# Local attention: a new order of calls on each engine, and the first half of four tiles neither scored nor normalised

## The chip, the cores and the metric

The kernel runs on the 8 cores of one Trainium2 chip. Every core works on its own 512 tokens of one of two sequences; nothing passes between the cores. The metric is the device time of the slowest core in microseconds, as the median of several executions.

## The reference

The program is one block with two parts. The first is a gated recurrence over 2048 tokens; the change does not touch it. The second is a stack of six layers on a width of 128, each of them a local attention and a feed-forward layer, both with a residual:

```
for i in range(DEPTH):                                  # 6 layers
    x = attn_layer(shift_tokens(x), Wqkv[i], q_scale[i], k_scale[i], Wo[i]) + x
    x = ffn_layer(shift_tokens(x), ln_g[i], ln_b[i], W1[i], b1[i], W2[i], b2[i]) + x

def attn_layer(x, Wqkv, qs, ksc, Wo):                   # 16 heads of 64
    q, k, v = split(x @ Wqkv); q = l2norm(q) * qs; k = l2norm(k) * ksc
    q, k = rotated by position (cos, sin, scale)
    out = local_attention(q, k, v)      # windows of 32; keys of this window and the one before
    return out @ Wo
```

Inside local attention the scores of 32 queries against 64 keys get a mask and a softmax and weigh 64 values.

## The kernel before

**Tiles.** After the recurrence each core holds a region of 768 tokens, 256 of them ahead of its own 512, because each layer looks back 34 tokens. A layer works on tiles of 128 tokens. Layer l needs results only from token START[l] on (86, 120, 154, 188, 222, 256), so it begins with tile KEY_TILE[l] (0, 0, 0, 1, 1, 1). That makes N = 33 tiles in a row over the six layers; one of them (the first of layer 2) gives only keys and values, the other 32 attend (ATTENDS). The feed-forward layer goes over pairs of tiles: 17 parts (PARTS) of up to 256 tokens, each woven into the iteration after its last tile (WOVEN). In what follows an iteration is **woven** if it carries such a part, and **plain** if not; they mostly alternate.

**One iteration.** The order of the work is written out by hand: each engine has a loop over i in which every step is called for a tile at a fixed distance from i. The steps of tile j, with the engine and the line that the profile shows:

- POOL: `tokens` copies the shifted tokens into xs (L2018 to L2020); `table` scales the rotary tables (L2029); `add_q` and `add_k` add the two halves of the rotation, qr += t2 (L2035) and kr += t3 (L2039); `probabilities` multiplies the exponentials with the reciprocal sums (L2045).
- PE: `queries`, `keys`, `values` (L2061, four matmuls of 512 columns each; queries and keys share the banks QK0, values the banks S0); `turn_q`, `turn_k`, the transposes of qr and kr (L2086; turn_q into S0, turn_k into O0); `similar`, the scores of half f (L2111, into S0 + f); `turn_p` (L2123); `outputs` (L2136); `mixed`, the product with Wo (L2146); for a part `ff_sum` (L2154), `ff_in` (L2165), `ff_out` (L2173).
- ACT: `squares` (L2206), `norms`, three small operations on rn (L2211 to L2213), `turned_q` (L2221), `key_halo` (L2227), `turned_k` (L2233), `values` (L2240), `softmax` of half f (L2247), `turned_p` (L2255), `outputs` (L2264); for a part `ff_values` (L2273 to L2279), `ff_squares` (L2291), `ff_rstd` (L2296 to L2298, with a table load), `ff_shift` (L2286), `ff_gelu` (L2306, and a table load L2309 behind the last).
- DVE: `query_parts` and `key_parts`, the products with the tables (L2342 to L2344), `square_sums` k = 0 for the queries and 1 for the keys (L2383), `query_norm` and `key_norm`, qr and kr times rn (L2360), `masked` (L2389), `from_maximum` (L2398, L2399), `sums` (L2406, L2407), `add_output` (L2414); for a part `ff_center` (L2420), `ff_normed` (L2426), `ff_hidden` (L2432), `ff_residual` (L2439).
- SP: shifts the values by one window within vs, two DMAs behind each `values` of ACT (L1994, L1996), and loads the next layer's weights.

Semaphores count the steps; a tile's query_norm waits for `rnorm` (norms on ACT) and `q_added` (add_q on POOL), key_norm for `k_added`, turn_q for `rotq` (query_norm) and `v_in` (the bank S0 emptied by values on ACT), queries of the next tile for `k_parts`, and tokens(j) for `v_mm` of tile j - 2 and for `xa_ready` of the parts of the layer before that reach its columns. Each engine works strictly in its written order, so a step that waits holds all that is written behind it.

Of the kernel before, what the change touches and what calls it, by code (L numbers as in the profile page):

```python
# [14 lines left out]
P = 128  # L15
# [137 lines left out]
def adaln_block(nc, a, out):  # L153

    with ExitStack() as top:
# [19 lines left out]
        with ExitStack() as attn:  # L175
            s.h = sbuf(nc, attn, "attn_in", [P, REGION])
            s.y = sbuf(nc, attn, "recurrent_out", [P, REGION])
            R, FF = a["L0_attn_Wu1"].shape[1], a["L0_attn_Wff1"].shape[1]
            s.wu1 = sbuf(nc, attn, "gate_wu1", [P, R])
            s.wu2 = sbuf(nc, attn, "gate_wu2", [R, P])  # L180
            s.gate_vecs = sbuf(nc, attn, "gate_vectors", [P, 3])
            s.gate = sbuf(nc, attn, "output_gate", [P, REGION])
            s.wff = sbuf(nc, attn, "gate_wff13", [P, 2, FF])
            s.wff2 = sbuf(nc, attn, "gate_wff2", [P, FF // P, P])
            with ExitStack() as conv:
                s.conv = sbuf(nc, conv, "conv_out", [P, STREAM])
# [20 lines left out]
            s.kt = sbuf(nc, attn, "kt", [P, PAIRS, HALO + TILE])  # L207
            s.pt = sbuf(nc, attn, "pt", [P, PAIRS, 4, 2, WIN])
# [1506 lines left out]
def gate_and_ff(nc, s):  # L1715
# [9 lines left out]
    with ExitStack() as c:  # L1725
# [12 lines left out]
        with nc.Block() as block:  # L1738
# [7 lines left out]
            @block.gpsimd  # L1746
            def _(pool):


                own = Link(pool, q["pool"])  # L1750
                own(pool.memset(s.xa[:, 0:XPAD + FIRST], 0.0))
                own(pool.memset(s.xb[:, 0:XPAD], 0.0))
                own(pool.memset(s.vs[0:HALO, 0, 1, :], 0.0))
                own(pool.memset(s.qt[:], 0.0))
                own(pool.memset(s.kt[:], 0.0))
                own(pool.memset(s.pt[:], 0.0))
                for k, value in enumerate((-1e-24, 2.0 ** 20 * 1e-24, 10 * float(np.log(2.0)))):
                    own(pool.memset(s.biases[:, k:k + 1], value))
# [144 lines left out]
def windowed_layers(nc, s, out):  # L1903
# [19 lines left out]

    PARTS = [(l, max(lo, START[l]), lo + 2 * TILE, BASE[l] + lo // TILE + 1 - KEY_TILE[l])
# [9 lines left out]
    with ExitStack() as c:  # L1934
# [6 lines left out]
        tabs, masks, xb, vs, qt, kt, pt, biases = s.tabs, s.masks, s.xb, s.vs, s.qt, s.kt, s.pt, s.biases  # L1941
# [12 lines left out]
        pr = sb("pr", [P, PAIRS, 2, 2 * WIN])  # L1954
        rs = sb("rs", [P, 2 * PAIRS])
        bias_of = {"floor": biases[:, 0:1], "floor20": biases[:, 1:2], "ten_octaves": biases[:, 2:3]}
# [19 lines left out]
        ssq_to = lambda j, k: before(j + 1) + j + 1 if k else before(j + 1) + max(j, 0)  # L1976

# [8 lines left out]
        with nc.Block() as block:  # L1986
# [21 lines left out]
            def _(pool):  # L2008
# [32 lines left out]
                def probabilities(j):  # L2041
                    if ATTENDS[j]:
                        pool.wait_ge(q["sums"], before(j) + 1)
                        prh = pr[:].rearrange("p m f j -> p (m f) j")
                        pool.tensor_tensor(prh, prh, rs[:].unsqueeze(2).broadcast_to([P, 2 * PAIRS, 64]), ALU.mult)\  # L2045
# [3 lines left out]
                for i in range(-1, N + 2):  # L2049
                    tile(add_q, i - 1)  # L2050
                    tile(tokens, i)
                    tile(add_k, i - 1)
                    tile(probabilities, i - 2)
                    tile(table, i + 1)

            @block.tensor
            def _(pe):
# [21 lines left out]
                def values(j):  # L2079
                    past(pe, "v_in", j)  # L2080
                    past(pe, "s1_in", 2 * before(j + 1))
# [20 lines left out]
                def similar(j, f):  # L2102
                    if not ATTENDS[j]:
                        return
                    if f == 0:
# [21 lines left out]
                def outputs(j):  # L2127
                    if not ATTENDS[j]:
                        return
                    pe.wait_ge(q["pt_in"], 4 * before(j) + 4)  # L2130
                    pe.wait_ge(q["v_in"], j + 1)
                    pe.wait_ge(q["v_shifted"], 32 * j + 16)
                    for k in range(2):
                        for m in range(PAIRS):
                            for e in range(2):
                                ins = pe.matmul(ps[HALF[e], O0 + k, 64 * m:64 * m + 64],  # L2136
                                                vs[:, j % 2, 1 - k, DH * (2 * m + e):DH * (2 * m + e) + DH],
                                                pt[:, m, 2 * k + e].rearrange("p f i -> p (f i)"), start=True, stop=True)
                        ins.then_inc(q["o_mm"], 1)
# [57 lines left out]
            def _(act):  # L2197
# [17 lines left out]
                def turned_q(j):  # L2215
                    if not ATTENDS[j]:
                        return
                    past(act, "sim", 2 * before(j))
# [5 lines left out]
                def key_halo(j):  # L2224
                    past(act, "sim", 2 * before(j))
# [16 lines left out]
                def softmax(j, f):  # L2242
                    if not ATTENDS[j]:
                        return
                    past(act, "pt_mm", 2 * before(j))
                    act.wait_ge(q["smax"], 2 * before(j) + f + 1)
# [65 lines left out]
                for i in range(-2, N + 1):  # L2312
# [7 lines left out]
                    ff(ff_shift, i)  # L2320
                    tile(turned_p, i, 1)
                    ff(ff_gelu, i, 0)
                    tile(turned_p, i, 0)
                    ff(ff_gelu, i, 1)
                    tile(squares, i + 2, 1)
                    tile(outputs, i, 0)
                    ff(ff_gelu, i, 2)
                    tile(outputs, i, 1)
                    tile(values, i + 1)
                    tile(softmax, i + 1, 0)  # L2330
                    tile(norms, i + 2)
                    tile(key_halo, i + 2)

            @block.vector
            def _(dve):
# [49 lines left out]
                def masked(j, f):  # L2385
                    if ATTENDS[j]:
                        past(dve, "exp", 2 * before(j) - 1 + f)
                        dve.wait_ge(q["sim"], 2 * before(j) + f + 1)
# [4 lines left out]
                def from_maximum(j):  # L2393
                    if not ATTENDS[j]:
                        return
                    for f in range(2):
                        dve.wait_ge(q["s1_in"], 2 * before(j) + f + 1)
                        own(dve.tensor_reduce(mx[:, f, :], s1[:, f], AX_X, ALU.max))  # L2398
                        dve.tensor_tensor(s1[:, f], s1[:, f], mx[:, f, :].unsqueeze(2).broadcast_to([P, PAIRS, 64]),  # L2399
                                          ALU.subtract).then_inc(q["smax"], 1)  # L2400

                def sums(j):
                    if ATTENDS[j]:
                        dve.wait_ge(q["exp"], 2 * before(j) + 2)
                        past(dve, "p_ready", before(j))
                        own(dve.tensor_reduce(rs[:], pr[:].rearrange("p m f j -> p (m f) j"), AX_X, ALU.add))  # L2406
                        dve.reciprocal(rs[:], rs[:]).then_inc(q["sums"], 1)  # L2407
# [36 lines left out]
                for i in range(-2, N + 2):  # L2444
                    tile(add_output, i - 1)
                    tile(query_norm, i + 1)
# [108 lines left out]
```

## Time and profile before

| what | us |
|---|---|
| median of 3 runs | 1538.46 (1537.98 to 1540.59) |
| the profiled execution | 1530.04 |
| its span on the slowest core (core 0) | 1528.2 |
| spans of the 8 cores | 1517.8 to 1528.2 |
| first matmul of the six layers | at 812.3 |
| busy: PE, DVE, ACT, POOL | 1200.3, 1161.8, 907.2, 706.1 |

The page of the profile gives busy times of whole engines. Where work is handed round between four engines several times in an iteration, the timeline of one iteration says more: a row has its start, its duration, the engine, the line of the kernel, what it writes and reads, how many instructions are merged in it, and in brackets how long the engine was idle ahead of it and which instruction ended the wait.

### The profile page before, as it was taken

Reading aid. Unit: us, or ns where it says so; the run is one execution under the profiler, and the core shown is the slowest. Engines: PE = TensorE matmul, PEld = TensorE weight load, DVE = VectorE, ACT = ScalarE, POOL = GpSimd, SP = SyncE. Lnnn points to the kernel's source line nnn. Section 1 sums busy time; section 2 is a strip of 40 time slices with the busy share of each in tenths; the row PEclk is TensorE's granted clock in tenths of the full one; section 3 lists DMA queues with packets and bytes.
Section 4 is the critical chain, followed back from the end, with each engine's and each line's share of the span. In section 5 each row is a group of like instructions: output and inputs, shape, how many; then the busy total and the mean of one; then the engine's idle time right before and its main releaser. Section 6 shows DMA issues by size and latency. Waiting matters only on the chain. (4 is left out here: it accounts for less than half of the span.)

```text
span 1528.2 us, 54246 instructions; the slowest of 8 cores (1517.8 to 1528.2 us)
## 1 busy us (share of the span) xinstructions
PE 1200.3 (79%) x22822; PEld 889.1 (58%) x22822; DVE 1161.8 (76%) x2979; ACT 907.2 (59%) x1849; POOL 706.1 (46%) x687
## 2 busy tenths in 40 slices
PE   4145788888888889897775788888788888888885
PEld 2034666666666677776542566666466565666663
DVE  5578989999899888663354888887778888888861
ACT  4245555555566666463242577777667777777762
POOL 0326666676667776664113444333433344333420
PEclk9566878777698989798876999999999999999996
DMA  2200000000000000000032011210120031211100
GB/s 55 62 1 2 4 3 4 4 4 4 3 4 4 4 4 5 3 5 4 4 104 73 26 29 29 74 57 29 57 74 20 24 102 29 90 40 29 29 15 21
DMA packets 23363, 43.17 MB, mean 28 GB/s; under 512 B 4849, under 2 KB 15537, under 8 KB 22354
## 3 DMA queue, kind: packets, MB, share of 16 engines
q1 hardware_dynamic: 23122, 39.71, 8.9%
q8 instruction: 181, 2.97, 0.8%
q14 instruction: 60, 0.49, 0.1%
HBM read 22.27 MB, written 0.26 MB: 15 GB/s over the span
## 5 line engine op out<-in xcount | busy, mean ns | idle before, releaser
L2061 PE MATMUL ps<-layer_wqkv,xs 128*128 128x512 f32 x392 | 194.3, 620 | 15.2 <-POOL xs L2020 5.8
L1460 DVE TENSOR_TENSOR_SCAN ps<-small_consts,ps 128x64 f32<-128x64 f32 x512 | 150.0, 293 | 22.9 <-DVE rc_resets L1414 0.9
L547 POOL TENSOR_TENSOR rc_state_decayed<-rc_state,rc_p 128x256 f32<-128x256 f32 x128 | 91.2, 713 | 89.9 <-DVE rc_state L1475 88.8
L2111 PE MATMUL ps<-kt,qt 128*64 128x64 f32 x2048 | 84.4, 244 | 56.4 <-ACT kt L2233 56.4
L2045 POOL TENSOR_TENSOR pr<-pr,rs 128x1024 f32<-128x1024 f32 x32 | 60.9, 1902 | 141.7 <-DVE rs L2407 141.7
L2018 POOL COPY xs<-xa 64x160 f32<-64x160 f32 x33 | 10.2, 309 | 241.9 <-PE ps L2061 184.2
L1447 DVE TENSOR_TENSOR ps<-rc_thresholds,ps 128x60 f32<-128x60 f32 x512 | 113.0, 221 | 10.5
L2111 PEld LDWEIGHTS ps<-kt,qt 128*64 128x64 f32 x2048 | 76.1, 156 | 71.3 <-issue 71.3
L2061 PEld LDWEIGHTS ps<-layer_wqkv,xs 128*128 128x128 f32 x392 | 70.4, 197 | 72.0 <-issue 69.6
L2255 ACT ACTIVATE pt<-ps 64x512 f32<-64x512 f32 x128 | 75.5, 590 | 60.5 <-PE ps L2123 58.6
L789 PE MATMUL ps<-rc_ux,rc_kd_rows 32*64 32x128 f32 x1024 | 67.7, 334 | 30.5 <-DVE rc_ux L1469 28.4
L2206 ACT ACTIVATE squares<-ps 128x1024 f32<-128x1024 f32 x65 | 66.4, 1022 | 40.8 <-PE ps L2061 40.6
L2039 POOL TENSOR_TENSOR kr<-kr,k_parts 128x1024 f32<-128x1024 f32 x33 | 77.8, 2359 | 14.9 <-DVE k_parts L2344 12.4
L2035 POOL TENSOR_TENSOR qr<-qr,q_parts 128x1024 f32<-128x1024 f32 x32 | 77.3, 2416 | 14.6 <-DVE q_parts L2344 14.6
L2383 DVE TENSOR_REDUCE rn<-squares 128x16 f32<-128x1024 f32 x65 | 78.5, 1207 | 0.0
L2221 ACT ACTIVATE qt<-ps 64x1024 f32<-64x1024 f32 x64 | 65.2, 1019 | 20.8 <-PE ps L2086 19.3
L1475 DVE TENSOR_TENSOR rc_state<-rc_state_decayed,ps 128x256 f32<-128x256 f32 x128 | 53.0, 414 | 31.5 <-PE ps L789 30.1
L2136 PEld LDWEIGHTS ps<-pt,vs 128*64 128x64 f32 x2048 | 63.6, 140 | 18.9 <-ACT pt L2255 13.5
L2360 DVE TENSOR_TENSOR qr<-qr,rn 128x1024 f32<-128x1024 f32 x32 | 66.9, 2090 | 9.1 <-ACT rn L2213 9.1
L2136 PE MATMUL ps<-pt,vs 128*64 128x64 f32 x2048 | 68.0, 226 | 1.7 <-ACT pt L2255 1.7
L746 PE MATMUL ps<-conv_out,rc_w 128*128 128x128 f32 x304 | 58.8, 341 | 12.8 <-ACT rc_k_raw L1225 12.7
L1469 DVE TENSOR_TENSOR rc_ux<-ps,small_consts 128x128 f32<-128x128 f32 x128 | 36.4, 285 | 42.4 <-PE ps L780 41.8
(320 smaller groups left out, 3511.5 us busy)
## 6 DMA issues: line engine op xcount, KB each, us to landing
vs<-vs SPq DMA_DIRECT2D x33, 384.0 KB, 3.5
layer_wqkv<-in_wqkv SPq DMA_DIRECT2D x6, 1536.0 KB, 8.8
vs<-vs SPq DMA_DIRECT2D x32, 128.0 KB, 3.4
layer_wo_pairs<-in_wo SPq DMA_DIRECT2D x6, 512.0 KB, 9.2
layer_w<-in_w SPq DMA_DIRECT2D x6, 341.0 KB, 7.7
layer_w<-in_w SPq DMA_DIRECT2D x6, 192.0 KB, 6.5
x_stream<-in_x SPq DMA_DIRECT2D x4, 256.0 KB, 7.4
gate_wff<-in_L_attn_Wff SPq DMA_DIRECT2D x3, 256.0 KB, 3.6
```

The source lines that it names most:

```text
L547: return pool.tensor_tensor(out, x, y, ALU.mult)
L789: ins = pe.matmul(ps[HALF[k // 2], DS + k % 2, 0:2 * DK], kdx[QUAD[k], par, t, :], ux[QUAD[k]].rearrange("p m v -> p (m v)"), start=True, ...
L1447: dve.tensor_tensor(at_link(k)[:, :, :, 1:], of_block, at_link(k)[:, :, :, 0:1].broadcast_to([P, 2, 2, NTH]), ALU.is_gt).then_inc(q["above ...
L1460: dve.tensor_tensor_scan(links[:, to:to + SCAN], s.ratios, links[:, link(k):link(k) + SCAN], 0.0, ALU.mult, ALU.add).then_inc(q["resets"], 1)
L2035: pool.tensor_tensor(qr[:], qr[:], t2[:], ALU.add).then_inc(q["q_added"], 1)
L2039: pool.tensor_tensor(kr[:], kr[:], t3[:], ALU.add).then_inc(q["k_added"], 1)
L2061: ins = pe.matmul(ps[:, bank0 + m, :], xs[:, j % 2, HALO:HALO + TILE], wqkv[:, l % 2, col + 512 * m:col + 512 * m + 512], start=True, stop ...
L2111: ins = pe.matmul(ps[HALF[k], S0 + f, 64 * m:64 * m + 64], qt[:, m, n, :], kt[:, m, WIN * n:WIN * n + 2 * WIN], start=True, stop=True)
L2136: ins = pe.matmul(ps[HALF[e], O0 + k, 64 * m:64 * m + 64], vs[:, j % 2, 1 - k, DH * (2 * m + e):DH * (2 * m + e) + DH], pt[:, m, 2 * k + e ...
L2255: act.activation(pt[HALF[f], 4 * h:4 * h + 4, :, f, :].rearrange("p m n i -> p (m n) i"), ps[HALF[f], O0 + h, :].rearrange("p (n i) -> p n ...
L2360: return dve.tensor_tensor(heads(dst[:]), heads(dst[:]), rn[:, norm:norm + HEADS].unsqueeze(2).broadcast_to([P, HEADS, DH]), ALU.mult)
L2383: dve.tensor_reduce(dst, heads(sq[:, k, :]), AX_X, ALU.add).then_inc(q["ssq"], 1)
```

## The change

It has three parts. First, a new order of the calls in the loops. All loops run over the same range of i now, and the calls of ACT are written one iteration later, which by itself moves nothing; POOL's order is the same as before but for where its loop begins.

- PE: turn_q(i+1) stands ahead of ff_sum 0 and queries(i+2); outputs is two calls, with ff_in 2 between them.
- ACT: norms stands behind the second outputs and ahead of both softmax halves, values behind these; turned_q ahead of ff_squares and of squares k = 0.
- DVE: query_norm(i+2) stands at the end of the iteration, behind key_parts and ahead of ff_residual and the next add_output; square_sums k = 1 stands ahead of ff_hidden 2 and key_parts; from_maximum is one call for each half, with ff_hidden 0 between them.

Second, FIRST_HALF marks the attending tiles in which all results that a later step reads lie in the second 64 queries: the first tiles of layers 0, 1, 4 and 5. For these similar, masked, from_maximum and softmax run for f = 1 alone, and sums and probabilities touch only that half. Third, pr lives longer and is set to zero once in the stage before, so that the unscored half holds numbers.

```
+                own(pool.memset(s.pr[:], 0.0))
...
+    FIRST_HALF = [int(a and START[l] - 1 >= t * TILE + TILE // 2) for (l, t), a in zip(PLACE, ATTENDS)]
+    halves = lambda j: sum(2 - h for a, h in zip(ATTENDS[:max(j, 0)], FIRST_HALF) if a)
+    half = lambda j, f: halves(j) + f + 1 - FIRST_HALF[j]
+    has = lambda j, f: ATTENDS[j] and f >= FIRST_HALF[j]
...
+                        prh, r = pr[:].rearrange("p m f j -> p (m f) j"), rs[:]
+                        if FIRST_HALF[j]:
+                            prh, r = pr[:, :, 1, :], rs2[:, :, 1]
...
-                for i in range(-2, N + 1):
+                for i in range(FIRST, LAST):
+                    tile(turn_q, i + 1)
+                    ff(ff_sum, i, 0)
                     tile(queries, i + 2)
-                    ff(ff_sum, i, 0)
-                    tile(turn_q, i + 1)
                     tile(turn_k, i + 1)
...
-                    tile(outputs, i)
+                    tile(outputs, i, 0)
                     ff(ff_in, i, 2)
+                    tile(outputs, i, 1)
                     tile(values, i + 1)
...
+                for i in range(FIRST, LAST):
+                    ff(ff_shift, i - 1)
+                    tile(turned_p, i - 1, 1)
+                    ff(ff_gelu, i - 1, 0)
+                    tile(turned_p, i - 1, 0)
+                    ff(ff_gelu, i - 1, 1)
+                    tile(squares, i + 1, 1)
+                    tile(outputs, i - 1, 0)
+                    ff(ff_gelu, i - 1, 2)
+                    tile(outputs, i - 1, 1)
+                    tile(norms, i + 1)
+                    tile(softmax, i, 0)
                     tile(softmax, i, 1)
+                    tile(values, i)
+                    tile(key_halo, i + 1)
                     ff(ff_values, i)
+                    tile(turned_q, i + 1)
+                    ff(ff_squares, i)
                     tile(squares, i + 2, 0)
-                    ff(ff_squares, i)
-                    tile(turned_q, i + 1)
                     tile(turned_k, i + 1)
                     ff(ff_rstd, i)
...
                     tile(add_output, i - 1)
-                    tile(query_norm, i + 1)
                     ff(ff_center, i)
                     tile(key_norm, i + 1)
                     tile(sums, i)
...
                     tile(masked, i + 1, 1)
+                    tile(from_maximum, i + 1, 0)
                     ff(ff_hidden, i, 0)
-                    tile(from_maximum, i + 1)
+                    tile(from_maximum, i + 1, 1)
                     ff(ff_hidden, i, 1)
+                    tile(square_sums, i + 2, 1)
+                    ff(ff_hidden, i, 2)
                     tile(key_parts, i + 2)
-                    ff(ff_hidden, i, 2)
-                    tile(square_sums, i + 2, 1)
+                    tile(query_norm, i + 2)
                     ff(ff_residual, i)
```

## Rows read from the trace of the kernel before

**Rows 1.** Busy time by engine over a plain and a woven iteration.

```profile
core 0: us, PE busy (x) PEld busy (x) DVE busy (x) ACT busy (x) POOL busy (x), PEclk, DMA share, GB/s
1264.00:1305.00 41.00, 34.27 (x384) 24.80 (x383) 35.14 (x44) 30.02 (x49) 16.34 (x15) 1.00 0.09 27
```

**Rows 2.** Timeline, the hand-over from tile to tile behind a plain iteration.

```profile
1303.16 1.21 DVE L2383 TENSOR_REDUCE rn<-squares 128x16 f32<-128x1024 f32 x1
...
1303.64 1.03 ACT L2240 ACTIVATE vs<-ps 128x1024 f32<-128x1024 f32 x1 [1.25 <-PE ps L2061]
1303.74 0.31 POOL L2018 COPY xs<-xa 64x160 f32<-64x160 f32 x1 [6.20 <-PE ps L2061]
...
1304.56 0.62 ACT L2247 ACTIVATE pr<-s 128x512 f32<-128x512 f32 x1
...
1304.78 2.36 POOL L2039 TENSOR_TENSOR kr<-kr,k_parts 128x1024 f32<-128x1024 f32 x1
...
1305.78 0.32 ACT L2213 ACTIVATE rn<-rn,norm_biases 128x32 f32<-128x32 f32 x1
...
1306.13 2.08 DVE L2360 TENSOR_TENSOR qr<-qr,rn 128x1024 f32<-128x1024 f32 x1 [0.42 <-ACT rn L2213]
...
1308.36 1.06 PE L2086 MATMUL ps<-small_consts,qr 128*128 128x128 f32 x8
```

**Rows 3.** One source line: query_norm, durations in ns min/median/max.

```profile
L2360 DVE TENSOR_TENSOR qr<-qr,rn x32: 1224/2082/3142, 828.8 to 1469.4; 128x1024 f32<-128x1024 f32 x32
```

**Rows 4.** Timeline, behind a woven iteration.

```profile
1286.55 2.35 POOL L2039 TENSOR_TENSOR kr<-kr,k_parts 128x1024 f32<-128x1024 f32 x1 [0.18 <-POOL xs L2020]
...
1286.85 3.14 DVE L2360 TENSOR_TENSOR qr<-qr,rn 128x1024 f32<-128x1024 f32 x1
```

**Rows 5.** Timeline, the plain iteration: first transpose of tile i+1, then DVE.

```profile
1289.91 1.21 DVE L2360 TENSOR_TENSOR kr<-kr,rn 128x1024 f32<-128x1024 f32 x1
1290.13 1.06 PE L2086 MATMUL ps<-small_consts,qr 128*128 128x128 f32 x8 [1.72 <-DVE qr L2360]
...
1297.48 0.69 DVE L2389 TENSOR_TENSOR s<-ps,masks 128x512 f32<-128x512 f32 x1 [0.95 <-PE ps L2111]
1298.09 0.68 DVE L2398 TENSOR_REDUCE mx<-s 128x8 f32<-128x512 f32 x1
1298.80 0.69 DVE L2399 TENSOR_TENSOR s<-s,mx 128x512 f32<-128x512 f32 x1
```

**Rows 6.** Timeline, the woven iteration: key_norm, the second inner step, its end.

```profile
1308.88 1.22 DVE L2360 TENSOR_TENSOR kr<-kr,rn 128x1024 f32<-128x1024 f32 x1
...
1317.38 0.48 DVE L2432 SCALAR_TENSOR_TENSOR hid<-ps,layer_vectors,gel 128x256 f32<-128x256 f32 x1 [0.58 <-ACT gel L2306]
...
1318.74 1.03 PE L2165 MATMUL ps<-ff_values,layer_w 128*128 128x256 f32 x4
...
1321.22 1.22 DVE L2342 TENSOR_TENSOR kr<-ps,tab 128x1024 f32<-128x1024 f32 x1 [0.33 <-ACT squares L2206]
...
1323.33 1.28 ACT L2309 ACT_TABLE_LOAD   x1
1323.56 0.47 DVE L2432 SCALAR_TENSOR_TENSOR hid<-ps,layer_vectors,gel 85x256 f32<-85x256 f32 x1
...
1331.03 1.06 PE L2086 MATMUL ps<-small_consts,qr 128*128 128x128 f32 x8 [1.47 <-DVE qr L2360]
```

**Rows 7.** Timeline, the start of the layers: POOL begins while query_norm runs.

```profile
828.82 1.35 DVE L2360 TENSOR_TENSOR qr<-qr,rn 128x1024 f32<-128x1024 f32 x1 [1.10 <-ACT rn L2213]
829.04 1.72 POOL L2029 TENSOR_TENSOR tab<-rotary_tables,layer_qk_scales 128x256 f32<-128x256 f32 x1
```

**Rows 8.** Who waited for whom, 900 to 1528 us: engine line <- releaser, total, times, longest.

```profile
POOL xs L2018 <- DVE xa L2439: 57.7, 6, 9.7
```

**Rows 9.** One source line: add_output, one in each iteration that has one.

```profile
L2414 DVE TENSOR_TENSOR xb<-xa,ps x32: 289/290/292, 865.1 to 1505.2; 128x128 f32<-128x128 f32 x32
```

**Rows 10.** Timeline: POOL's first instruction of the layers.

```profile
810.50 0.72 POOL L2029 TENSOR_TENSOR tab<-rotary_tables,layer_qk_scales 128x256 f32<-128x256 f32 x1 [22.24 <-remote]
```

More of the change, by code:

```diff
@@ L207, in adaln_block @@
             s.kt = sbuf(nc, attn, "kt", [P, PAIRS, HALO + TILE])
+            s.pr = sbuf(nc, attn, "pr", [P, PAIRS, 2, 2 * WIN])
             s.pt = sbuf(nc, attn, "pt", [P, PAIRS, 4, 2, WIN])
@@ L1953, in windowed_layers @@
         mx = sb("mx", [P, 2, PAIRS])
[L1954 removed]
         rs = sb("rs", [P, 2 * PAIRS])
+        rs2 = rs[:].rearrange("p (m f) -> p m f", f=2)
         bias_of = {"floor": biases[:, 0:1], "floor20": biases[:, 1:2], "ten_octaves": biases[:, 2:3]}
@@ L1976, in windowed_layers @@
         ssq_to = lambda j, k: before(j + 1) + j + 1 if k else before(j + 1) + max(j, 0)
+        FIRST, LAST = -5, N + 4
         def tile(step, j, *more):
@@ L2080, in values @@
                     past(pe, "v_in", j)
-                    past(pe, "s1_in", 2 * before(j + 1))
+                    past(pe, "s1_in", halves(j + 1))
                     projected(j, 2 * INNER, 2, S0).then_inc(q["v_mm"], 1)
@@ L2102, in similar @@
                 def similar(j, f):
-                    if not ATTENDS[j]:
+                    if not has(j, f):
                         return
-                    if f == 0:
+                    if f == FIRST_HALF[j]:
                         pe.wait_ge(q["qt_in"], 2 * before(j) + 2)
@@ L2125, in turn_p, with outputs @@
                     ins.then_inc(q["pt_mm"], 1)
-                def outputs(j):
+                def outputs(j, k):
                     if not ATTENDS[j]:
                         return
[L2130 to L2139, printed above, removed]
+                    if k == 0:
+                        pe.wait_ge(q["pt_in"], 4 * before(j) + 4)
+                        pe.wait_ge(q["v_in"], j + 1)
+                        pe.wait_ge(q["v_shifted"], 32 * j + 16)
+                    for m in range(PAIRS):
+                        for e in range(2):
+                            ins = pe.matmul(ps[HALF[e], O0 + k, 64 * m:64 * m + 64],
+                                            vs[:, j % 2, 1 - k, DH * (2 * m + e):DH * (2 * m + e) + DH],
+                                            pt[:, m, 2 * k + e].rearrange("p f i -> p (f i)"), start=True, stop=True)
+                    ins.then_inc(q["o_mm"], 1)
                 def mixed(j):
@@ L2217, in turned_q @@
                         return
-                    past(act, "sim", 2 * before(j))
+                    past(act, "sim", halves(j))
                     act.wait_ge(q["q_t"], before(j) + 1)
@@ L2224, in key_halo @@
                 def key_halo(j):
-                    past(act, "sim", 2 * before(j))
+                    past(act, "sim", halves(j))
                     past(act, "kt_in", j)
@@ L2242, in softmax @@
                 def softmax(j, f):
-                    if not ATTENDS[j]:
+                    if not has(j, f):
                         return
                     past(act, "pt_mm", 2 * before(j))
-                    act.wait_ge(q["smax"], 2 * before(j) + f + 1)
+                    act.wait_ge(q["smax"], half(j, f))
                     act.activation(pr[:, :, f, :], s1[:, f, :, :], ACT.Exp, scale=DH ** 0.5).then_inc(q["exp"], 1)
@@ L2311, in _ @@
                 act.preload_act_table_set(LN_EXP)
-                for i in range(-2, N + 1):
+                for i in range(FIRST, LAST):
+                    ff(ff_shift, i - 1)
[9 more added lines that the diff above has]
+                    tile(softmax, i, 0)
                     tile(softmax, i, 1)
+                    tile(values, i)
+                    tile(key_halo, i + 1)
                     ff(ff_values, i)
+                    tile(turned_q, i + 1)
+                    ff(ff_squares, i)
                     tile(squares, i + 2, 0)
-                    ff(ff_squares, i)
-                    tile(turned_q, i + 1)
                     tile(turned_k, i + 1)
                     ff(ff_rstd, i)
[L2320 to L2332, printed above, removed]
             @block.vector
@@ L2385, in masked @@
                 def masked(j, f):
-                    if ATTENDS[j]:
-                        past(dve, "exp", 2 * before(j) - 1 + f)
-                        dve.wait_ge(q["sim"], 2 * before(j) + f + 1)
+                    if has(j, f):
+                        past(dve, "exp", halves(j) - 1 + f)
+                        dve.wait_ge(q["sim"], half(j, f))
                         dve.tensor_tensor(s1[:, f], ps[:, S0 + f, :].rearrange("p (m j) -> p m j", j=64),
@@ L2391, in masked, with from_maximum @@
                            .then_inc(q["s1_in"], 1)
-                def from_maximum(j):
-                    if not ATTENDS[j]:
+                def from_maximum(j, f):
+                    if not has(j, f):
                         return
[L2396 to L2400, printed above, removed]
+                    dve.wait_ge(q["s1_in"], half(j, f))
+                    own(dve.tensor_reduce(mx[:, f, :], s1[:, f], AX_X, ALU.max))
+                    dve.tensor_tensor(s1[:, f], s1[:, f], mx[:, f, :].unsqueeze(2).broadcast_to([P, PAIRS, 64]),
+                                      ALU.subtract).then_inc(q["smax"], 1)
                 def sums(j):
                     if ATTENDS[j]:
-                        dve.wait_ge(q["exp"], 2 * before(j) + 2)
+                        dve.wait_ge(q["exp"], halves(j + 1))
                         past(dve, "p_ready", before(j))
-                        own(dve.tensor_reduce(rs[:], pr[:].rearrange("p m f j -> p (m f) j"), AX_X, ALU.add))
-                        dve.reciprocal(rs[:], rs[:]).then_inc(q["sums"], 1)
+                        if FIRST_HALF[j]:
+                            own(dve.tensor_reduce(rs2[:, :, 1], pr[:, :, 1, :], AX_X, ALU.add))
+                            dve.reciprocal(rs2[:, :, 1], rs2[:, :, 1]).then_inc(q["sums"], 1)
+                        else:
+                            own(dve.tensor_reduce(rs[:], pr[:].rearrange("p m f j -> p (m f) j"), AX_X, ALU.add))
+                            dve.reciprocal(rs[:], rs[:]).then_inc(q["sums"], 1)
                 def add_output(j):
@@ L2443, in _ @@
                 dve.wait_ge(s.tabs_in, 32)
-                for i in range(-2, N + 2):
+                for i in range(FIRST, LAST):
                     tile(add_output, i - 1)
-                    tile(query_norm, i + 1)
                     ff(ff_center, i)
```

12 lines of the change are left out of this document (5 added, 7 removed).

## The prediction

> **What bounds the kernel now.** I read the windows of the layers first, then the waits, then the timeline of two neighbouring iterations. The recurrence ahead of the layers is untouched, so all that can move lies behind 810 us [rows 10] of the 1528.2. add_output marks the iterations: 32 of them from 865.1 to 1505.2, so 31 intervals of 20.6 us in the mean [rows 9]. Over a plain and a woven iteration, 41 us, DVE is busy for 35.1, PE for 34.3, ACT for 30.0, at the full clock of 2.4 GHz (granted clock 1.00) [rows 1]. No engine is full: the time is set by a loop of hand-overs, in which DVE has the least room.
>
> The loop's costliest place is between two tiles [rows 2]. values of PE ends at 1303.6; ACT empties the bank (1.03), does a softmax half, then the three steps of norms, over at 1306.10. query_norm starts at 1306.13 and should take 1.22, its minimum [rows 3], but takes 2.08. The reader is to see why: POOL's add_k began at 1304.78 and ends at 1307.14, and query_norm ends 1.07 behind that. Behind a woven iteration it is worse: add_k from 1286.55 to 1288.90, query_norm from 1286.85 for 3.14, so it again ends 1.09 behind add_k [rows 4]. The two engines do not run two such operations at once, and the later one stands still. The median of the 32 is 2.08, the longest 3.14 [rows 3]. Only when query_norm is done can turn_q start (1308.36), and until then queries of the tile after have already been computed, but nothing that leads to the scores.
>
> **The change part by part.** I lay out a plain and a woven iteration, with t = 0 at the end of key_parts, all durations from rows.
>
> *Who comes first at the lock.* norms now stands right behind the second outputs of ACT. From the last outputs matmul, ACT needs 0.6 for its copy (an estimate, by the softmax of 512 columns, 0.62) and 1.05 for norms (1305.05 to 1306.10 in rows 2): rn is ready 1.7 later. PE meanwhile does values, 1.9, and then POOL copies tokens for 1.04 (1303.74 to 1304.78) [rows 2]: add_k can begin 2.9 later at the earliest. So rn is ready 1.2 ahead of add_k. In a woven iteration the last gelu is followed by a table load of 1.28 [rows 6] before the outputs copy; rn is then ready 2.95 behind gelu, key_parts ends 0.4 + 2.33 = 2.75 behind it, and add_k can begin about 3.5 behind it. query_norm starts within 0.2 of t = 0 and first in both. It takes 1.3, and add_k waits.
> What that costs is shown once: at 828.82 query_norm was first, and POOL's table, 0.72 alone [rows 10], took 1.72 [rows 7]. I take the full 1.0 of waiting for add_k too: it ends at 1.3 + 2.3 = 3.6, and key_norm starts at 3.7. If add_k were not held (the other end), key_norm would start at 2.7. The Trainium skill (page SBUF — State Buffer, section "Who interferes with whom") has this as an exclusive lock: whoever issues first has the shared ports for the whole instruction, and the other is blocked, be it DVE or POOL. That speaks against the change, as an order cannot remove the collision; by that rule the sum is the one I make, and without it 1.0 an iteration better, some 30 us. The trace agrees, by the 1.72.
>
> *A plain iteration.* From key_norm (1289.91) to the end of key_parts (1303.16, where square_sums starts) are 13.25, of them 0.95 of waiting [rows 5, 2]; square_sums 1, 1.2, now lies inside. That is 12.3 + 1.2 + 3.7 = 17.2 if DVE waits for nothing else. Does it? v_in: ACT does norms, both softmax halves (1.2) and values (1.03) behind the outputs, and is done at t = 1.3; turn_q 1.4 to 2.5, queries to 4.3, turned_q (2.06) to 4.6, squares of the queries to 5.6; query_parts wants them at 3.7 + 2.5 = 6.2. Kept. turn_k follows key_norm at 5.0, turned_k ends at 7.2, similar 0 at 8.4; masked wants it at 9.7. Kept. Behind it the squares of the keys come 0.1 late. So 17.3.
>
> *A woven iteration.* DVE has 0.7, 1.3 and 0.4 more (normed, three hidden, residual), the last in the shade of add_k. key_norm at 3.7; it, sums, query_parts, normed, square_sums 0, both masked, the first maximum and the first hidden take 9.5 by the starts of the same rows, so this is done at 13.2. Then a chain through three engines: ff_in 1.03, gelu 0.47, squares 1.03 (a copy of the size of values), square_sums 1.2, hidden 0.4, key_parts 2.33, and 0.4 of hand-overs: 13.2 + 6.9 = 20.1. The old one has the same chain and shows it as waits of 0.58 and 0.33 [rows 6]. v_in and PE (ff_out and mixed) are later here, at t = 2.3, so turn_q goes to 2.4, and squares of the queries to 6.6: query_parts of the plain iteration behind it starts 0.4 late.
>
> *Sum of a pair:* 17.3 + 0.4 + 20.1 = 37.8, against 1331.03 - 1290.13 = 40.9 before [rows 5, 6]. That is 3.1 less, and with 15 pairs 46.5.
> *What is given back:* residual now waits behind query_norm. In six iterations tokens waits for that residual (57.7 us, 6 times [rows 8]); there tokens runs 1.7 to 2.7 and add_k 2.8 to 5.1, key_norm starts at 5.2 and, after the 0.4 above, 1.1 is lost: 6.6.
> *The halves:* masked 0.61, the maximum and its subtraction 1.3 [rows 5] and half of sums 0.6 make 2.5 of DVE in each of 4 tiles, 10 at most. But turn_p waits for the probabilities of the tile before and the squares of the keys come when they came, so I take 0.3 for three and 1.5 for tile 0, where nothing else runs: 2.4. Nothing to 10 are the ends.
> *At nothing:* the memset of pr; POOL is idle for 22.24 ahead of the layers [rows 10]; were that gone, it would cost its own length, near 1 us. POOL's order and SP's queue are unmoved; the DMAs of vs start some 1.5 behind the old place relative to values, and outputs of that tile is over 8 us away. The split of outputs lets ff_in 2 start 1.0 sooner: in the chain already.
> Together 46.5 - 6.6 + 2.4 = 42.3, less 1 for hand-overs that I missed: 41. The profiled execution (1530.04, 1.8 more than its span) lies 8.4 below the median of 1538.46; I take 41 off both: 1489 and **1497**.
>
> **The rivals.**
> *A. Only the stall goes.* query_norm loses 27 us of stall (32 times a mean near 2.09, less 1.22), and the rest of the loop, now with values behind norms and two softmax halves, keeps its length: 1538.5 - 27 + 6.6 = 1518. For it: ACT is busy for 30 of 41 and has the longest row of steps in series. Against it: in my layout v_in has room in plain iterations.
> *B. DVE without add_k in its way,* as above, 30 better: 1467. Against it, rows 7.
> *C. Slower: add_k still wins.* If rn is ready behind the tokens copies, add_k goes first (0.15 to 2.5), query_norm ends at 3.6, and since turn_q now heads PE's iteration, it holds queries too: they run at 4.8 to 6.6, squares are ready at 8.0 and 8.4 in place of 6.2, and the pair takes 37.4 + 1.8 + 2.0 = 41.2. 15 times 0.3, with the 6.6, is 11: 1549. It decides when norms ends over 0.5 us (woven) or 1.2 us (plain) later than laid out. A single such iteration puts rn ahead again, which is against it.
> *D. No difference:* parts of A and of C cancel, and the calls' new order only changes which wait is seen: 1538.
>
> **How the numbers follow.** My forecast has 0.65, A 0.18, B 0.04, C 0.08, D 0.05. Faster by over 0.2% (about what a measurement can tell) is the first three, 0.87; slower is C, 0.08; 0.05 is left. The range reaches from 1480 (half of the way to a DVE that waits for nothing, 17.2 and 19.0 a pair, with the halves at their upper end) to 1522, which holds A with the halves at nothing. Outside are B, C, D and some of the tails, 0.2.
>
> **What would show it.** Right: query_norm at 1.2 to 1.4 in nearly all 32, and add_k at 3.3 in place of 2.36, starting behind it; turn_q to turn_q over a pair near 37.8; key_norm waiting for add_k; DVE's wait for rn gone; the six residual iterations about 1 longer. Wrong: query_norm still at 2 or more (C), the transposes waiting on values of ACT (A), add_k at 2.36 beside a short query_norm (B), or the layers' matmuls at 1.2 GHz for longer than before.

## The result, and the profile after

| | before | after |
|---|---|---|
| median of 6 runs each | 1538.22 us | 1513.24 us (1508.46 to 1517.20) |
| ratio, with 95% interval | | 0.9838 [0.9815, 0.9862] |
| profiled execution, its span | 1530.04, 1528.2 | 1514.09, 1512.3 |
| DVE busy, POOL busy (slowest core) | 1161.8, 706.1 | 1122.8, 727.4 |
| the layers: first to last query_norm, mean of the 8 cores | 636.3 | 613.6 |

The change is faster by 25.0 us, 1.6%, where 41 were forecast. The last line of the table comes from one row per core, of the kind in [rows 3] and in the first fence below: the time from the first start of query_norm to the last. It is the best measure of the layers, since the stretch ahead of them begins and ends at other times in every execution (the first query_norm at 819 to 836 us in the eight cores of this one), which drowns 3 us in the median. In some executions the cores of one die show a lower granted clock and are slower; the ratios and the medians below leave these out.

**Who comes first at the lock.** The spread of query_norm and of the three POOL operations ahead of it and behind, on core 0 of the kernel after (durations in ns, min/median/max, first and last start):

```profile
core 0 of [0, 1, 2, 3, 4, 5, 6, 7], span 1497.7 us
...
L2372 DVE TENSOR_TENSOR qr<-qr,rn x32: 1206/1216/1226, 824.3 to 1435.8; 128x1024 f32<-128x1024 f32 x32
...
L2048 POOL TENSOR_TENSOR kr<-kr,k_parts x33: 2351/2362/3267, 824.5 to 1436.0; 128x1024 f32<-128x1024 f32 x33
...
L2029 POOL TENSOR_TENSOR xs<-xs,core_columns x33: 187/189/1215, 808.4 to 1418.3; 64x1 f32<-64x1 f32 x33
```

The longest of 32 query_norms is now 1.23 us, where the median was 2.08 [rows 3]. The wait has gone to POOL, but not where I put it: add_k is at its 2.36 in the median. It is tokens that stands still, in 22 iterations on core 0, where add_k does in 4 (3.2 us and more). The timeline of core 0 behind a plain iteration, which answers to [rows 2]:

```profile
1280.01 0.32 POOL L2028 COPY xs<-xa 64x160 f32<-64x160 f32 x1
1280.30 1.21 DVE L2372 TENSOR_TENSOR qr<-qr,rn 128x1024 f32<-128x1024 f32 x1
1280.41 1.15 POOL L2029 TENSOR_TENSOR xs<-xs,core_columns 64x1 f32<-64x1 f32 x1
...
1281.64 2.36 POOL L2048 TENSOR_TENSOR kr<-kr,k_parts 128x1024 f32<-128x1024 f32 x1
1281.66 1.06 PE L2097 MATMUL ps<-small_consts,qr 128*128 128x128 f32 x8 [0.36 <-DVE qr L2372]
...
1284.11 1.23 DVE L2372 TENSOR_TENSOR kr<-kr,rn 128x1024 f32<-128x1024 f32 x1 [0.30 <-POOL kr L2048]
```

key_parts ends at 1280.38. query_norm starts without a wait for rn; the 64 single elements of tokens, 0.19 alone, take 1.15 and end where query_norm ends. add_k then starts at 1.26 and key_norm at 3.73, both as laid out (1.3 and 3.7), and turn_q is at 1.28 (1.4). An iteration in which tokens waits for the residual:

```profile
1260.23 1.23 DVE L2372 TENSOR_TENSOR qr<-qr,rn 128x1024 f32<-128x1024 f32 x1
1261.38 0.48 DVE L2454 SCALAR_TENSOR_TENSOR xa<-ps,layer_vectors,xb 128x256 f32<-128x256 f32 x1
1261.92 0.31 POOL L2027 COPY xs<-xa 64x160 f32<-64x160 f32 x1 [10.23 <-DVE xa L2454]
...
1262.78 1.04 PE L2097 MATMUL ps<-small_consts,qr 128*128 128x128 f32 x8
1262.96 2.35 POOL L2048 TENSOR_TENSOR kr<-kr,k_parts 128x1024 f32<-128x1024 f32 x1
...
1265.41 1.23 DVE L2372 TENSOR_TENSOR kr<-kr,rn 128x1024 f32<-128x1024 f32 x1 [2.14 <-POOL kr L2048]
```

key_parts ended at 1260.21, so key_norm stands at 5.20, the very place of the forecast, and DVE waits 2.14 for add_k. Six iterations are like this one, as POOL's wait for the residual shows (62.0 us, 6 times, from 900 us on; before: [rows 8]).

**The lengths.** From the end of one key_parts to the next, on core 0, most woven iterations take 19.9 to 20.1 (forecast 20.1; they run from 19.0 to 20.8), plain ones 17.75 (17.7 behind a woven one), a plain one behind a residual wait 18.82 (18.8). But six plain ones take 19.04 to 20.33. The second longest of them lies between the two timelines above, from 1260.21 to 1280.38, 20.17 long where 18.82 was due. Its PE rows show why:

```profile
1266.79 1.06 PE L2097 MATMUL ps<-small_consts,kr 128*128 128x128 f32 x8 [1.25 <-DVE kr L2372]
1270.09 1.11 PE L2134 MATMUL ps<-small_consts,pr 128*128 128x128 f32 x4 [2.24 <-POOL pr L2056]
1271.13 1.98 PE L2122 MATMUL ps<-kt,qt 128*64 128x64 f32 x32
1273.04 0.82 PE L2134 MATMUL ps<-small_consts,pr 128*128 128x128 f32 x4
```

Windows over two of these rows and the one behind them (length, PE's busy time and instructions, then the granted clock, the DMA share and GB/s):

```profile
1266.79:1267.85 1.06, 1.06 (x8) 1.00 0.00 0
...
1271.13:1273.10 1.97, 1.97 (x34) 0.50 0.03 8
1275.51:1277.50 1.99, 1.99 (x65) 1.00 0.00 0
```

PE stood idle for 1.25 us ahead of turn_k and for 2.24 behind it, and then the granted clock is 0.50, which is 1.2 GHz: the 32 score matmuls take 1.98. This is one of the tiles whose first half is skipped, and what is skipped is the work that PE would have done in those 2.24 us.

### The profile page after: what moved, and what is told of

Same layout as the page of the kernel before. It is cut to its first block and busy times, and to the rows that moved or that the text cites. A ratio compares the mean times of both kernels' runs of the same rounds, so it can differ in the third digit from the quotient of the medians.

```text
span 1512.3 us, 53968 instructions; the slowest of 8 cores (1497.7 to 1512.3 us)
## 1 busy us (share of the span) xinstructions
PE 1208.6 (80%) x22694; PEld 888.0 (59%) x22694; DVE 1122.8 (74%) x2967; ACT 904.4 (60%) x1845; POOL 727.4 (48%) x688
## 5 line engine op out<-in xcount | busy, mean ns | idle before, releaser
L2056 POOL TENSOR_TENSOR pr<-pr,rs 128x1024 f32<-128x1024 f32 (+1 forms) x32 | 57.5, 1796 | 101.0 <-DVE rs L2422 92.0
L2122 PE MATMUL ps<-kt,qt 128*64 128x64 f32 x1920 | 76.7, 239 | 30.9 <-ACT kt L2245 30.9
L2122 PEld LDWEIGHTS ps<-kt,qt 128*64 128x64 f32 x1920 | 69.0, 151 | 45.1 <-issue 45.1
L2048 POOL TENSOR_TENSOR kr<-kr,k_parts 128x1024 f32<-128x1024 f32 x33 | 81.3, 2462 | 17.1 <-DVE k_parts L2356 14.9
L2147 PE MATMUL ps<-pt,vs 128*64 128x64 f32 x2048 | 71.8, 227 | 2.7 <-ACT pt L2267 1.7
L2372 DVE TENSOR_TENSOR kr<-kr,rn 128x1024 f32<-128x1024 f32 x33 | 41.3, 1252 | 37.8 <-POOL kr L2048 37.1
L2157 PEld LDWEIGHTS ps<-ot,layer_wo_pairs 128*128 128x128 f32 x512 | 63.5, 196 | 9.2 <-issue 7.7
```

Of the source, the lines that this page charges most:

```text
L2048: pool.tensor_tensor(kr[:], kr[:], t3[:], ALU.add).then_inc(q["k_added"], 1)
L2122: ins = pe.matmul(ps[HALF[k], S0 + f, 64 * m:64 * m + 64], qt[:, m, n, :], kt[:, m, WIN * n:WIN * n + 2 * WIN], start=True, stop=True)
L2147: ins = pe.matmul(ps[HALF[e], O0 + k, 64 * m:64 * m + 64], vs[:, j % 2, 1 - k, DH * (2 * m + e):DH * (2 * m + e) + DH], pt[:, m, 2 * k + e ...
L2372: return dve.tensor_tensor(heads(dst[:]), heads(dst[:]), rn[:, norm:norm + HEADS].unsqueeze(2).broadcast_to([P, HEADS, DH]), ALU.mult)
```

## The experiments

Twelve runs followed, two of them repeats. Ratios are against the kernel before on the same chip; "layers" is the mean over the 8 cores from the first to the last query_norm, in one profiled execution of each. The intervals of the ratios, several microseconds wide, can't tell the first seven lines from each other. The layers part 608 to 610 from 614; the two lines of the order alone are themselves 2.1 apart, so less than that is not told apart.

| kernel | ratio, 95% interval | layers us |
|---|---|---|
| after | 0.9838 [0.9815, 0.9862] | 613.6 |
| after, again | 0.9869 [0.9819, 0.9919] | 613.9 |
| order_only | 0.9810 [0.9792, 0.9827] | 608.4 |
| order_again, the same | 0.9825 [0.9796, 0.9855] | 610.5 |
| half_first | 0.9836 [0.9795, 0.9877] | 607.9 |
| half_fill | 0.9816 [0.9786, 0.9846] | 609.3 |
| fill | 0.9841 [0.9819, 0.9862] | 614.4 |
| residual_first | 0.9899 [0.9874, 0.9925] | 621.0 |
| halves_only | 1.0013 [0.9984, 1.0042] | 635.4 |
| norms_early | 1.0077 [1.0046, 1.0108] | 647.1 |
| before_fill | 1.0156 [1.0136, 1.0175] | 661.5 |
| qnorm_late | 1.0323 [1.0294, 1.0352] | 688.0 |
| act_old | 1.0915 [1.0876, 1.0954] | 779.6 |

### The two parts, each alone

order_only is the kernel after with `FIRST_HALF = [0] * N`:

> The changed kernel with FIRST_HALF zero for all tiles: the new order alone, every tile scored and normalised whole. Theory (the order carries the gain, the halves next to nothing): 1512 to 1517 us, and the three plain iterations with a half tile, in which PE's scores ran at 1.2 GHz in the changed kernel, are no longer than before. Rival (the halves carry a part worth telling, 2.5 us of DVE in each of four tiles): 1519 to 1523 us.

Median 1506.4, below the 1512 to 1517 expected. halves_only is the kernel after with the loops of PE, ACT and DVE in their old order:

> The changed kernel with the old order of calls on PE, ACT and DVE: the halves alone. Theory (DVE waits on the squares of the keys anyway): 1535 to 1538 us, no difference that can be told but for 1.5 us at tile 0. Rival (DVE is the bound, so each half gives its 2.5 us): 1528 to 1530 us.

Median 1535.8: no difference, and the layers 0.9 us shorter. In the old order the three later half tiles do shorten their own iterations on core 0, from 20.26, 20.61 and 20.50 to 19.31, 19.45 and 19.45, but the woven iteration behind each becomes longer, from 20.3 or 20.4 to 21.2, 21.4 and 21.2. So the gain is the order's, and on top of it the halves cost 5.2 us of the layers (3.4 between the repeats). On core 0 of order_only the iteration that took 20.17 takes 18.83, and those of the two other later half tiles 17.86 and 18.82 in place of 19.04 and 20.01. PE's rows in the iteration that answers to the one above:

```profile
1265.81 1.06 PE L2097 MATMUL ps<-small_consts,kr 128*128 128x128 f32 x8 [1.26 <-DVE kr L2372]
1268.14 1.15 PE L2122 MATMUL ps<-kt,qt 128*64 128x64 f32 x32 [1.27 <-ACT kt L2245]
1269.22 0.66 PE L2134 MATMUL ps<-small_consts,pr 128*128 128x128 f32 x4
1269.81 1.15 PE L2122 MATMUL ps<-kt,qt 128*64 128x64 f32 x32
```

The idle time behind turn_k is 1.27, not 2.24, and both halves are scored at 2.4 GHz, done at 1270.96, 5.15 behind the start of turn_k; with one half skipped the other was done after 6.32 (1273.11). The other cores agree. Over the 8 cores of both runs of the kernel after, the iteration that was 19.04 takes 19.0 to 19.4 in all 16, and the other two take 19.98 or more in 14 and 16. In the two runs of the order alone the first takes 17.9 in all 16, and the other two 18.8 in 14 and 11.

### Is it the idle time? Work in its place

half_fill puts two matmuls of 512 columns on constants, into a bank that nothing reads, where the scores of tiles 6, 23 and 28 are skipped (the later half tiles):

```
                     tile(similar, i + 1, 0)
+                    if 0 < i + 1 < N and FIRST_HALF[i + 1]:
+                        fill(2)
```

> The changed kernel with two matmuls of 512 columns that nobody reads in place of the scores that a half tile skips (tiles 6, 23 and 28). Theory (the skipped scores leave a gap on PE, behind which the second half's scores run at 1.2 GHz): those scores take 1.15 in place of 1.98 us, the three iterations of 19.0 to 20.2 us fall to 17.9 to 18.9 as with all tiles whole, and the time comes 3 to 4 us below the changed kernel's, near 1510. Rival (a half tile's iteration is long because the probabilities are waited for): no change in these three, 1513.

Measured on core 0: 17.76, 18.71 and 18.72 in the three (within 0.02 of it on the other cores), and PE in the second:

```profile
1273.00 1.06 PE L2097 MATMUL ps<-small_consts,kr 128*128 128x128 f32 x8 [1.25 <-DVE kr L2380]
1273.90 1.88 PE L2190 MATMUL ps<-rotary_tables,ones 128*128 128x512 f32 x4
1276.31 0.66 PE L2134 MATMUL ps<-small_consts,pr 128*128 128x128 f32 x4 [0.53 <-POOL pr L2056]
1276.89 1.15 PE L2122 MATMUL ps<-kt,qt 128*64 128x64 f32 x32
```

Work that is worth nothing brings the scores back from 1.98 to 1.15. This run shows the cause of these three long iterations: what differs is what PE does in the place of the skipped half (it waits 0.53 there, not 2.24). It does not show that the whole falls with them. The three are 4.0 shorter together, but on core 0 others are longer, and the 30 iterations take 576.4 for 576.6; only in the mean of the cores are the layers 4.3 shorter. half_first keeps the skipped half for tile 0 alone, `FIRST_HALF = [1] + [0] * (N - 1)`. It was sent together with the kernel after, the order alone and one more, on one chip:

> The changed kernel once more, unaltered, beside the other three of this call, so that 1.5 to 4 us between them are compared on one chip. Both theories: a ratio of about 0.984 (1512 to 1514 us).

> The new order with no half skipped, once more, unaltered. Theory (the halves cost 2 to 4 us in all): 1509 to 1510 us, a ratio of about 0.981, under the changed kernel of this call. Rival (the difference was between chips): the changed kernel's ratio, 0.984.

> The changed kernel with the skipped half kept for tile 0 alone (the three later layers' first tiles are scored whole). Theory (a skipped half leaves PE idle and the scores behind it then run at 1.2 GHz; in the prologue nothing runs beside it and the half is saved outright): the three later half tiles take 17.8 to 18.8 us from key part to key part in place of 19.04, 20.17 and 20.01, and the prologue keeps its 1.5 us: 1507 to 1509 us, a microsecond or two under the kernel that skips no half. Rival (the halves' cost was chance, which iteration falls to 1.2 GHz shifts from kernel to kernel): 1511 to 1514 us as the changed kernel.

The times don't separate them (medians 1510.5, 1508.8, 1510.8; the 1507 to 1509 that I expected of half_first is missed). In the layers the kernel after is the longest: 613.9, against 610.5 and 607.9. On core 0 of half_first two of the three tiles take 17.93 and 18.82 as expected, but the third takes 21.55, with both halves of the scores at 1.98: 1.2 GHz also falls on iterations in which nothing is skipped. It did so in the kernel before too, where on core 0 a score half takes 1.77 to 1.98 in place of 1.15 in nine plain iterations. And one core of order_again has layers of 620.1 where most have 607 to 611, which I did not take apart.

So does filling every plain iteration help? fill adds two such matmuls ahead of turn_k and two behind it in each plain iteration; before_fill adds three ahead of turn_q and four behind turn_k to the kernel before:

```
-                    tile(turn_k, i + 1)
+                    if 0 < i < N - 1 and i not in WOVEN: fill(2)
+                    tile(turn_k, i + 1)
+                    if 0 < i < N - 1 and i not in WOVEN: fill(2)
```

> The changed kernel with two matmuls of 512 columns that nobody reads put behind queries and two behind turn_k in plain iterations, where PE idles for 1.0 and 1.3 us. Theory (plain iterations take 19.1 in place of 17.75 us and 20.1 in place of 18.8 us only because their scores run at 1.2 GHz behind that idling): the scores run at 2.4 GHz in nearly all iterations, the plain ones fall to 17.8 and 18.8 us, 1503 to 1508 us in all. Rival (the length of these iterations has another cause, or matmuls between others change nothing in the clock): 1512 to 1520 us with plain iterations of 19.1 and 20.1 us left.

> The control: the kernel before with such matmuls in plain iterations, three ahead of turn_q and four behind turn_k, where PE waits 1.7 and 2.2 us. Theory (before, the half clock hit few plain iterations and the loop ran through query_norm): 1532 to 1538 us, a gain of at most 6. Rival (the half clock cost the kernel before as much, so the fillers alone give what the change gives): 1520 to 1528 us.

In fill no score half on core 0 is at 1.98, and still nothing is gained: of the three plain iterations that took 17.75, two take 18.90 and 18.61, as turn_k and the scores stand behind matmuls that only fill, and the third takes 23.26 (18.6 to 20.1 on the other cores), which I did not take apart. The expected time is missed (the median is 1511.0). before_fill loses 1.6%, where a small gain was expected. The clock is the cause of the three long iterations with a half tile; a fill in every plain iteration costs what it gives back.

### The lock, taken apart

qnorm_late puts query_norm back behind add_output, and keeps all else of the kernel after:

```
                     tile(add_output, i - 1)
+                    tile(query_norm, i + 1)
...
-                    tile(query_norm, i + 2)
```

> The changed kernel with query_norm back behind add_output on DVE, all else as changed. Theory (the lock): add_k starts 0.2 to 0.8 us behind key_parts, query_norm at 1.3 to 2.8 behind it and stands still until 1.07 ahead of its end near 3.7 to 4.3; turn_q, now ahead of queries, is as late: 1525 to 1545 us. Rival (the early norms on ACT are enough): 1510 to 1518 us.

It is 3.2% slower than the kernel before. The timeline of core 0 behind a plain iteration:

```profile
1296.96 2.35 POOL L2048 TENSOR_TENSOR kr<-kr,k_parts 128x1024 f32<-128x1024 f32 x1
1297.61 0.29 DVE L2429 TENSOR_TENSOR xb<-xa,ps 128x128 f32<-128x128 f32 x1 [0.95 <-PE ps L2157]
1297.82 2.58 DVE L2372 TENSOR_TENSOR qr<-qr,rn 128x1024 f32<-128x1024 f32 x1
1300.54 1.30 PE L2097 MATMUL ps<-small_consts,qr 128*128 128x128 f32 x8 [2.96 <-DVE qr L2372]
```

add_k is first by 0.86, query_norm takes 2.58 and ends 1.09 behind it as in [rows 2], and now PE waits 2.96 at the head of its iteration, with queries behind it. That is the chain of rival C, though it is set off by add_output ahead of query_norm and not by a late rn. I had priced it at 1549; it costs 1588.

act_old is the kernel after with ACT's old order (values and a softmax half ahead of norms):

> The changed kernel with ACT's order of before: values and a softmax half ahead of norms; PE and DVE as changed. Theory (it is decided by who comes first at the lock): rn comes behind the token copies, add_k goes first, query_norm starts 1.5 us or more behind key_parts and takes over 2 us again, turn_q holds queries behind it; all or more than the gain is gone, 1532 to 1549 us. Rival (DVE's new order carries the gain whatever ACT does): 1510 to 1522 us with a short query_norm.

The median is 1679.3, far beyond what was expected. The run changes all of ACT's order, so it does not say what norms alone is worth. The timeline of core 0, woven:

```profile
1264.62 1.22 DVE L2372 TENSOR_TENSOR qr<-qr,rn 128x1024 f32<-128x1024 f32 x1 [2.17 <-ACT rn L2225]
...
1265.77 0.48 DVE L2454 SCALAR_TENSOR_TENSOR xa<-ps,layer_vectors,xb 128x256 f32<-128x256 f32 x1
...
1266.31 0.31 POOL L2027 COPY xs<-xa 64x160 f32<-64x160 f32 x1 [16.43 <-DVE xa L2454]
...
1267.34 2.35 POOL L2048 TENSOR_TENSOR kr<-kr,k_parts 128x1024 f32<-128x1024 f32 x1
```

query_norm wins the lock here, and it is no help: DVE waits 2.17 for rn, residual is queued behind it, tokens waits for residual and add_k for tokens. key_norm stands at 7.34. Behind plain iterations query_norm meets add_k and takes 2.08. norms_early is the reverse, the kernel before with norms ahead of values on ACT:

> The kernel before with one call moved: norms ahead of values on ACT. Theory (query_norm stands behind add_output, which waits for mixed, so an earlier rn alone cannot bring it ahead of add_k): query_norm stays at 2 us in plain iterations, 1534 to 1538 us. Rival (the late rn was all that held query_norm): query_norm at 1.2, 1515 to 1528 us.

No gain, as the theory has it, but a loss of 0.8% that neither side expected. On core 0:

```profile
1267.44 0.32 ACT L2211 ACTIVATE rn<-rn,norm_biases 128x32 f32<-128x32 f32 x1 [2.02 <-DVE rn L2383]
...
1267.81 2.36 POOL L2039 TENSOR_TENSOR kr<-kr,k_parts 128x1024 f32<-128x1024 f32 x1
...
1268.38 1.01 ACT L2240 ACTIVATE vs<-ps 128x1024 f32<-128x1024 f32 x1
...
1268.66 2.59 DVE L2360 TENSOR_TENSOR qr<-qr,rn 128x1024 f32<-128x1024 f32 x1
```

DVE's square_sums of the keys still lies behind key_parts, so ACT waits 2.02 for it, with values and both softmax halves queued behind. values ends at 3.11 behind key_parts where it was 1.42, and turn_q starts at 6.04 where it was 5.27. query_norm starts 0.5 sooner and takes 0.5 longer; it ends 1.08 behind add_k all the same.

residual_first is order_only with the residual ahead of query_norm in the six iterations in which tokens waits for it:

```
+                    if i in RES_FIRST: ff(ff_residual, i)
                     tile(query_norm, i + 2)
-                    ff(ff_residual, i)
+                    if i not in RES_FIRST: ff(ff_residual, i)
```

> The new order, no half skipped, and ff_residual ahead of query_norm in the six iterations whose residual waits for PE. Theory (KN stands at 5.2 there only because the residual waits 1.0 for ff_out after query_norm; ahead of it, query_norm would start 0.5 to 1.5 later and meet the tokens or add_k on POOL at their start): if query_norm still wins the lock, KN 4.8 in place of 5.2 and 2.4 us less, 1507 us. Rival (query_norm now issues behind POOL's add_k and takes 2.5 to 3.0 us in place of 1.2, so turn_q 1.5 to 2.5 later in six iterations): 6 to 12 us more, 1515 to 1521 us, and QN of 2.5 to 3.1 us in these six. I hold the rival the likelier, 6 in 10.

The median is 1519.8, within the rival's range, but by neither mechanism:

```profile
1269.68 0.48 DVE L2454 SCALAR_TENSOR_TENSOR xa<-ps,layer_vectors,xb 128x256 f32<-128x256 f32 x1 [0.98 <-PE ps L2184]
1270.08 1.21 DVE L2372 TENSOR_TENSOR qr<-qr,rn 128x1024 f32<-128x1024 f32 x1
1270.23 1.24 POOL L2027 COPY xs<-xa 64x160 f32<-64x160 f32 x1 [10.05 <-DVE xa L2454]
...
1272.19 2.35 POOL L2048 TENSOR_TENSOR kr<-kr,k_parts 128x1024 f32<-128x1024 f32 x1
```

query_norm is first again and takes 1.21, and tokens is held, 1.24 in place of 0.31. key_norm falls to 5.95 (5.20 in the order alone), so PE waits longer for it:

```profile
1276.02 1.06 PE L2097 MATMUL ps<-small_consts,kr 128*128 128x128 f32 x8 [1.79 <-DVE kr L2372]
1278.35 1.98 PE L2122 MATMUL ps<-kt,qt 128*64 128x64 f32 x32 [1.27 <-ACT kt L2245]
...
1281.30 1.25 PE L2122 MATMUL ps<-kt,qt 128*64 128x64 f32 x32
```

1.79 us ahead of turn_k where it was 1.26, and the scores are at 1.2 GHz in all six of these iterations on core 0. They are done 6.53 behind the start of turn_k, not 5.15: 1.38, and with the 0.75 of key_norm that is 2.13, what this iteration has become longer by (18.83 to 20.96). Together the six take 10.8 more than in order_only on core 0, where one of them was at 1.2 GHz already, and two plain iterations behind them 1.5 more each. Half a microsecond more of idle time ahead of turn_k thus went with scores that were done 1.4 later.

## Why the prediction was right, and where it was off

*That query_norm would be first, and what follows from it:* right, in all 32. The bound from [rows 7], that the one who comes later waits the whole operation out, held: little of the wait was saved, it went to the other engine (22 rows of tokens and 4 of add_k are about 1 us longer each, where the 32 query_norms had lost 27). The Trainium skill (page SBUF — State Buffer, section "Who interferes with whom") says that the issue order and not the shape of an operation decides who blocks. The trace agrees: 0.19 became 1.15. I was wrong about which operation would pay, tokens and not add_k in most iterations, which changed no sum. So one sign of being right, add_k at 3.3, is missing.

*The lengths of the new loop:* right within 0.1 where no other wait or the clock came in. Over 30 iterations of core 0, from the third tile's key_parts to the last's, order_only takes 571.9; my sum for the same, without the halves, was 15 times 37.8 and 6.6, 573.6.

*What was subtracted from:* **the step that failed.** The forecast took the pair of 40.9 [rows 5, 6] for all 15. On core 0 of the kernel before the same 30 iterations take 603.5, not 613.5, so the mean pair is 40.2, and they run from 37.4 to 41.8. The pair shown ends in a residual wait, and such pairs are longer than the mean. So the term of 46.5 - 6.6 = 39.9 measures 603.5 - 571.9 = 31.6. That is 8.3 less: the base was 10.0 too long, and the new loop came out 1.7 shorter than laid out. [rows 9] had the means to find it, but I read it wrongly. One tile of the 33 does not attend and has no add_output, so the 32 rows span 32 iterations and not 31 (one gap is 40.02 long): 640.1 / 32 = 20.0 in the mean and 40.0 a pair, where 31 intervals of 20.6 seemed to bear out the 40.9.

*The halves:* **wrong in sign.** I put them at 2.4, with nothing as the lower end. Tile 0's own iteration does fall by the 1.5 laid out on core 0 (17.98 in order_only, 16.48), but the next one is 0.8 longer. The other three cost 1.2 to 1.3 each, and the layers are 3.1 to 5.5 us longer with them (613.6 and 613.9 against 608.4 and 610.5). On core 0, 571.9 becomes 576.6, so the gain there is 603.5 - 576.6 = 26.9. Alone on the old order they gave 0.9 at most. I had named matmuls at 1.2 GHz as a sign, and given it no price. For the layers as a whole that sign did not come: their mean granted clock on core 0 is 0.96 before and after. It is 0.98 in the order alone.

*The sum:* 39.9 less 8.3 for the base and the loop, less 4.7 for the halves, is 26.9 on core 0, which had the longest layers of the kernel before; the mean of the cores is 22.7 and the time's 25.0. The range held it.

*The rivals.* A's 1518 is near the 1513 measured, but not by its mechanism: the loop did shorten as laid out, and the transposes, whose waiting on ACT's values was A's sign, wait 10.3 us for it in all the layers of core 0. C's chain is what qnorm_late shows; its price was low by 39 us, as I took a pair to lose 0.3, and the layers lose 51.7 over 32 iterations, 1.6 in each. B's sign as I wrote it, add_k at 2.36 beside a short query_norm, has its two lengths in the trace, but add_k starts behind query_norm and tokens is held in its place, so B is excluded.

*What stays open:* only query_norm's place and ACT's order were put back alone. PE's new order, the earlier square_sums and the split of from_maximum and of outputs had no run of their own, so how the gain is shared among them is not shown.

## What to carry to other kernels

When a per-iteration gain is multiplied, the base must be the mean over all iterations, not the pair that was looked at, which was chosen for its clear wait. Take it from the first and last row of a step that every iteration has, or count the iterations that lack it: here key_parts gives 20.1, and add_output, with one row missing, seemed to give 20.6. Work taken off PE where it has to wait anyway can make the rest slower: look at how long PE idles without it, and at what runs behind that. A step moved to the head of an engine's queue must have its input ready there: here norms moved alone loses 0.8%, and the new order without query_norm's new place or without ACT's loses 3.2 and 9% against the kernel before.

## What the runs showed of the hardware

The lock between DVE and POOL holds the smallest operation as well: 64 elements took 1.15 us in place of 0.19 beside a vector operation on other data. And the granted clock of PE fell to 1.2 GHz (0.50) in the midst of stretches at 2.4 (1.00). On core 0 it did so in both iterations with idle times of 1.25 and 2.24 us around turn_k's 1.06 (half skipped) and in all four with 1.79 and 1.26 or 1.27 (residual_first); behind 1.25 and 1.27 it mostly stayed, and in a few iterations it fell as well, not the same ones in every profile. What picks these stays open.
